# New order tables for the four engines of a graph-attention and expert kernel: early stages rearranged

### Which function is being tuned?

```python
def _L0_gnn_ref(h, adj, W, a, gamma, beta):
    Wh = jnp.matmul(h, W)
    s1 = jnp.einsum('bnf,f->bn', Wh, a1)
    s2 = jnp.einsum('bnf,f->bn', Wh, a2)
    e = s1[:, :, None] + s2[:, None, :]
    e = jnp.where(e > 0, e, ALPHA * e)
    e = jnp.where(adj > 0, e, NEG)
    attention = jax.nn.softmax(e, axis=2)
    h_prime = jnp.matmul(attention, Wh)
    ...                                   # layer norm with gamma, beta
    return jax.nn.gelu(hn, approximate=False)

def _L0_ffn_ref(x, gamma, beta, Wr, br, W1, b1, W2, b2):
    ...                                   # xn: layer norm of x
    logits = jnp.einsum('bsd,de->bse', xn, Wr) + br
    top_vals, top_idx = jax.lax.top_k(logits, K)     # K = 2 of E = 8
    w = jax.nn.softmax(top_vals, axis=-1)
    ...                                   # w_full: w spread over the 8 experts
    for e in range(E):
        h = jax.nn.gelu(jnp.einsum('bsd,dh->bsh', xn, W1[e]) + b1[e], approximate=False)
        y_e = jnp.einsum('bsh,hd->bsd', h, W2[e]) + b2[e]
        y = y + y_e * w_full[..., e, None]
    return y

x = x + _L0_gnn_ref(_layernorm(x, axis=-1), adj, ...)    # x: (128, 128, 128), adj the same
x = x + _L0_ffn_ref(_layernorm(x, axis=-1), ...)         # D = 128, H = 256
```

### Which lines change?

All four tables are rewritten; no operation of the computation and no wait is changed, and the number of `warm` transposes rises. On VectorE `mask.1` goes behind `scores.0` and `norm_stats.1`; `split_W1_lo.1` goes behind `ffn_norm.0`; `gates.0` goes ahead of `project.1`, with `normalise.2` ahead of it and `norm_stats.3` behind. On ScalarE `softmax.0` goes ahead of `mix.0`, `mix.1` and `turn_rows.0` go behind `ffn_norm.0`, and the last two `split_W1_hi` go among the first experts. On TensorE `turn_W.0` goes ahead of `node_scores.0`, `project.1` ahead of `up.0.0`, and `gatesT.0` and `bias_term.0` ahead of `down.0.1` and `up.0.2`. On GpSimd `split_b2.0` goes ahead of `ffn_norm.0`, and the last two `split_W1_lo` go behind `project.1` and `affine.1`. Later blocks change places here and there by one or two stages. The diff is cut to the first part of each table.

```diff
     "PE": """
-        warm.0 warm.0 warm.0 warm.0 warm.0 warm.0 warm.0 warm.0 warm.0 warm.0 node_scores.0 turn_W.0
-        warm.0 warm.0 warm.0 W_a.0 warm.0 warm.0 mix.0 warm.0 warm.0 scores.0 node_scores.1 gnn_rows.0
         warm.0 warm.0 warm.0 warm.0 warm.0 warm.0 warm.0 warm.0 warm.0 warm.0 warm.0 warm.0 warm.0
-        probT.0 warm.0 warm.0 warm.0 warm.0 warm.0 warm.0 project.0 mix.1 scores.1 warm.0 warm.0 warm.0
+        turn_W.0 node_scores.0 warm.0 warm.0 W_a.0 warm.0 warm.0 warm.0 mix.0 gnn_rows.0 scores.0 warm.0
         warm.0 warm.0 warm.0 warm.0 warm.0 warm.0 warm.0 warm.0 warm.0 warm.0 warm.0 warm.0 warm.0
-        warm.0 warm.0 warm.0 warm.0 turn_rows.0 warm.0 warm.0 warm.0 warm.0 warm.0 warm.0 warm.0 warm.0
-        warm.0 warm.0 warm.0 ffn_norm.0 warm.0 warm.0 warm.0 warm.0 warm.0 warm.0 warm.0 warm.0 warm.0
-        warm.0 warm.0 warm.0 warm.0 warm.0 probT.1 warm.0 warm.0 warm.0 warm.0 warm.0 logits.0 up.0.0
-        project.1 up.0.1 down.0.0 up.0.2 gatesT.0 down.0.1 bias_term.0 up.0.3 up.0.4 down.0.2 down.0.3
-        up.0.5 up.0.6 up.0.7 scores.2 ffn_norm.1 down.0.4 down.0.5 logits.1 up.1.0 down.0.6 down.0.7
-        probT.2 up.1.1 mix.2 up.1.2 project.2 down.1.0 gatesT.1 down.1.1 bias_term.1 up.1.3 up.1.4
-        up.1.5 scores.3 down.1.2 up.1.6 down.1.3 up.1.7 down.1.4 probT.3 down.1.5 mix.3 ffn_norm.2
...
+        warm.0 warm.0 warm.0 warm.0 warm.0 warm.0 probT.0 node_scores.1 warm.0 warm.0 project.0 warm.0
+        warm.0 warm.0 warm.0 warm.0 warm.0 warm.0 warm.0 warm.0 warm.0 mix.1 warm.0 warm.0 warm.0 warm.0
+        warm.0 warm.0 warm.0 warm.0 scores.1 warm.0 warm.0 warm.0 warm.0 warm.0 warm.0 warm.0 warm.0
+        warm.0 warm.0 warm.0 warm.0 warm.0 warm.0 warm.0 warm.0 warm.0 warm.0 warm.0 warm.0 warm.0
+        warm.0 ffn_norm.0 turn_rows.0 warm.0 probT.1 warm.0 warm.0 warm.0 warm.0 logits.0 warm.0 warm.0
+        warm.0 warm.0 warm.0 warm.0 warm.0 warm.0 warm.0 warm.0 project.1 up.0.0 warm.0 up.0.1 down.0.0
+        gatesT.0 bias_term.0 down.0.1 up.0.2 up.0.3 down.0.2 up.0.4 down.0.3 up.0.5 up.0.6 up.0.7
+        scores.2 ffn_norm.1 down.0.4 down.0.5 logits.1 up.1.0 down.0.6 probT.2 down.0.7 up.1.1 down.1.0
+        mix.2 gatesT.1 up.1.2 project.2 bias_term.1 down.1.1 up.1.3 up.1.4 up.1.5 scores.3 down.1.2
+        up.1.6 down.1.3 up.1.7 down.1.4 probT.3 down.1.5 mix.3 ffn_norm.2 down.1.6 down.1.7 logits.2
...
     "ACT": """
-        node_scores.0 turn_W.0 W_a.0 scores.0 mix.0 softmax.0 split_W1_hi.0 probT.0 node_scores.1
-        gnn_rows.0 split_W1_hi.1 split_W1_hi.2 affine.0 scores.1 split_W1_hi.3 mix.1 turn_rows.0
-        softmax.1 ffn_norm.0 probT.1 up.0.0 up.0.1 up.0.2 gatesT.0 affine.1 up.0.3 up.0.4 up.0.5 up.0.6
-        up.0.7 ffn_norm.1 softmax.2 up.1.0 probT.2 up.1.1 mix.2 gatesT.1 up.1.2 up.1.3 up.1.4 affine.2
...
+        turn_W.0 node_scores.0 W_a.0 scores.0 softmax.0 mix.0 probT.0 gnn_rows.0 split_W1_hi.0
+        split_W1_hi.1 node_scores.1 affine.0 scores.1 softmax.1 ffn_norm.0 turn_rows.0 probT.1 mix.1
+        up.0.0 up.0.1 gatesT.0 split_W1_hi.2 up.0.2 affine.1 split_W1_hi.3 up.0.3 up.0.4 up.0.5 up.0.6
+        up.0.7 ffn_norm.1 softmax.2 up.1.0 probT.2 up.1.1 mix.2 gatesT.1 up.1.2 up.1.3 up.1.4 up.1.5
+        affine.2 up.1.6 softmax.3 probT.3 up.1.7 mix.3 ffn_norm.2 up.2.0 up.2.1 up.2.2 up.2.3 gatesT.2
...
     "DVE": """
-        norm_stats.0 mask.0 node_scores.0 mask.1 scores.0 norm_stats.1 probT.0 split_W1_lo.0 project.0
-        node_scores.1 affine.0 split_W1_lo.1 ffn_stats.0 scores.1 ffn_norm.0 norm_stats.2 probT.1 logits.0
-        norm_stats.3 project.1 gates.0 affine.1 normalise.2 bias_term.0 down.0.0 down.0.1 ffn_stats.1 down.0.2
-        down.0.3 node_scores.2 ffn_norm.1 mask.2 scores.2 down.0.4 normalise.3 down.0.5 down.0.6 norm_stats.4
-        logits.1 down.0.7 gates.1 node_scores.3 probT.2 project.2 bias_term.1 down.1.0 mask.3 affine.2
...
+        norm_stats.0 mask.0 node_scores.0 scores.0 probT.0 norm_stats.1 mask.1 project.0 affine.0
+        split_W1_lo.0 node_scores.1 ffn_stats.0 scores.1 ffn_norm.0 split_W1_lo.1 probT.1 norm_stats.2
+        logits.0 normalise.2 gates.0 project.1 bias_term.0 affine.1 down.0.0 norm_stats.3 down.0.1
+        ffn_stats.1 node_scores.2 down.0.2 ffn_norm.1 mask.2 down.0.3 scores.2 down.0.4 normalise.3
+        down.0.5 mask.3 down.0.6 logits.1 probT.2 gates.1 norm_stats.4 down.0.7 node_scores.3
...
     "POOL": """
-        norm_stats.0 norm_stats.1 project.0 ffn_stats.0 split_W1_lo.2 split_W1_lo.3 ffn_norm.0 logits.0
-        split_b2.0 project.1 norm_stats.2 norm_stats.3 affine.1 normalise.2 ffn_stats.1 ffn_norm.1
-        normalise.3 logits.1 project.2 affine.2 norm_stats.4 ffn_stats.2 ffn_norm.2 normalise.4
...
+        norm_stats.0 project.0 norm_stats.1 ffn_stats.0 split_b2.0 ffn_norm.0 norm_stats.2 logits.0
+        normalise.2 project.1 split_W1_lo.2 affine.1 split_W1_lo.3 ffn_stats.1 norm_stats.3 ffn_norm.1
+        logits.1 normalise.3 project.2 affine.2 norm_stats.4 ffn_stats.2 ffn_norm.2 normalise.4 logits.2
+        project.3 affine.3 ffn_stats.3 ffn_norm.3 logits.3 project.4 affine.4 ffn_stats.4 ffn_norm.4
...
```

More of the change, by code:

```diff
@@ L56 @@
-        up.0.5 up.0.6 up.0.7 scores.2 ffn_norm.1 down.0.4 down.0.5 logits.1 up.1.0 down.0.6 down.0.7
-        probT.2 up.1.1 mix.2 up.1.2 project.2 down.1.0 gatesT.1 down.1.1 bias_term.1 up.1.3 up.1.4
-        up.1.5 scores.3 down.1.2 up.1.6 down.1.3 up.1.7 down.1.4 probT.3 down.1.5 mix.3 ffn_norm.2
-        down.1.6 down.1.7 project.3 up.2.0 logits.2 up.2.1 up.2.2 up.2.3 gatesT.2 up.2.4 bias_term.2
-        down.2.0 scores.4 down.2.1 up.2.5 down.2.2 down.2.3 probT.4 up.2.6 ffn_norm.3 up.2.7 down.2.4
@@ new lines @@
+        gatesT.0 bias_term.0 down.0.1 up.0.2 up.0.3 down.0.2 up.0.4 down.0.3 up.0.5 up.0.6 up.0.7
+        scores.2 ffn_norm.1 down.0.4 down.0.5 logits.1 up.1.0 down.0.6 probT.2 down.0.7 up.1.1 down.1.0
+        mix.2 gatesT.1 up.1.2 project.2 bias_term.1 down.1.1 up.1.3 up.1.4 up.1.5 scores.3 down.1.2
+        up.1.6 down.1.3 up.1.7 down.1.4 probT.3 down.1.5 mix.3 ffn_norm.2 down.1.6 down.1.7 logits.2
+        up.2.0 project.3 up.2.1 up.2.2 up.2.3 gatesT.2 down.2.0 bias_term.2 down.2.1 up.2.4 down.2.2
@@ L65 @@
+        up.2.5 scores.4 up.2.6 up.2.7 down.2.3 down.2.4 probT.4 ffn_norm.3 down.2.5 down.2.6 up.3.0
+        logits.3 mix.4 up.3.1 up.3.2 down.2.7 project.4 gatesT.3 down.3.0 bias_term.3 up.3.3 up.3.4
+        down.3.1 down.3.2 up.3.5 up.3.6 up.3.7 down.3.3 ffn_norm.4 down.3.4 down.3.5 up.4.0 logits.4
+        down.3.6 up.4.1 down.3.7 up.4.2 gatesT.4 down.4.0 bias_term.4 down.4.1 up.4.3 up.4.4 up.4.5
+        down.4.2 up.4.6 down.4.3 down.4.4 down.4.5 up.4.7 down.4.6 down.4.7
     """,
     "ACT": """
-        node_scores.0 turn_W.0 W_a.0 scores.0 mix.0 softmax.0 split_W1_hi.0 probT.0 node_scores.1
@@ L68 @@
-        gnn_rows.0 split_W1_hi.1 split_W1_hi.2 affine.0 scores.1 split_W1_hi.3 mix.1 turn_rows.0
-        softmax.1 ffn_norm.0 probT.1 up.0.0 up.0.1 up.0.2 gatesT.0 affine.1 up.0.3 up.0.4 up.0.5 up.0.6
-        up.0.7 ffn_norm.1 softmax.2 up.1.0 probT.2 up.1.1 mix.2 gatesT.1 up.1.2 up.1.3 up.1.4 affine.2
-        up.1.5 up.1.6 softmax.3 probT.3 up.1.7 ffn_norm.2 mix.3 up.2.0 up.2.1 up.2.2 up.2.3 gatesT.2
-        affine.3 up.2.4 softmax.4 up.2.5 up.2.6 ffn_norm.3 probT.4 mix.4 up.2.7 up.3.0 up.3.1 up.3.2
@@ L73 @@
-        gatesT.3 affine.4 up.3.3 up.3.4 up.3.5 up.3.6 up.3.7 ffn_norm.4 up.4.0 up.4.1 up.4.2 up.4.3
-        gatesT.4 up.4.4 up.4.5 up.4.6 up.4.7
+        turn_W.0 node_scores.0 W_a.0 scores.0 softmax.0 mix.0 probT.0 gnn_rows.0 split_W1_hi.0
+        split_W1_hi.1 node_scores.1 affine.0 scores.1 softmax.1 ffn_norm.0 turn_rows.0 probT.1 mix.1
+        up.0.0 up.0.1 gatesT.0 split_W1_hi.2 up.0.2 affine.1 split_W1_hi.3 up.0.3 up.0.4 up.0.5 up.0.6
+        up.0.7 ffn_norm.1 softmax.2 up.1.0 probT.2 up.1.1 mix.2 gatesT.1 up.1.2 up.1.3 up.1.4 up.1.5
@@ L75 @@
+        affine.2 up.1.6 softmax.3 probT.3 up.1.7 mix.3 ffn_norm.2 up.2.0 up.2.1 up.2.2 up.2.3 gatesT.2
+        affine.3 up.2.4 up.2.5 up.2.6 softmax.4 up.2.7 ffn_norm.3 probT.4 up.3.0 mix.4 up.3.1 up.3.2
+        gatesT.3 up.3.3 up.3.4 affine.4 up.3.5 up.3.6 up.3.7 ffn_norm.4 up.4.0 up.4.1 gatesT.4 up.4.2
+        up.4.3 up.4.4 up.4.5 up.4.6 up.4.7
     """,
     "DVE": """
-        norm_stats.0 mask.0 node_scores.0 mask.1 scores.0 norm_stats.1 probT.0 split_W1_lo.0 project.0
-        node_scores.1 affine.0 split_W1_lo.1 ffn_stats.0 scores.1 ffn_norm.0 norm_stats.2 probT.1 logits.0
@@ L79 @@
-        norm_stats.3 project.1 gates.0 affine.1 normalise.2 bias_term.0 down.0.0 down.0.1 ffn_stats.1 down.0.2
-        down.0.3 node_scores.2 ffn_norm.1 mask.2 scores.2 down.0.4 normalise.3 down.0.5 down.0.6 norm_stats.4
-        logits.1 down.0.7 gates.1 node_scores.3 probT.2 project.2 bias_term.1 down.1.0 mask.3 affine.2
-        down.1.1 scores.3 down.1.2 ffn_stats.2 down.1.3 down.1.4 ffn_norm.2 normalise.4 probT.3 down.1.5
```

(21 more changed lines are left out.)

### What does the profiler show before the change?

The page is one execution under the profiler, slowest core; times in us unless marked ns, Lnnn a source line. Parts: engine busy times, 40 slices in busy tenths (PEclk is TensorE's granted clock), DMA queues, the critical chain, the costliest instruction groups (busy, mean ns, idle before and its releaser), DMA issues.

```text
span 147.2 us, 3111 instructions; the slowest of 8 cores (145.8 to 147.2 us)
## 1 busy us (share of the span) xinstructions
PE 137.9 (94%) x1009; PEld 129.8 (88%) x1009; DVE 101.4 (69%) x458; ACT 84.3 (57%) x171; POOL 43.2 (29%) x77
## 2 busy tenths in 40 slices
PE   5986999399999999999999999999999999999991
PEld 5765989399999999999889989989989999999991
DVE  1257968998999999776898783394974546516643
ACT  2249998355896387792856884164093164165320
POOL 6304277874353215319330203020241021000000
PEclk9999999959999999999999999999999999999999
DMA  3688980000001000000010000000200000020001
GB/s 91 148 252 192 278 228 2 2 0 4 0 0 38 4 0 0 0 0 4 2 53 0 7 0 0 0 0 4 73 0 0 0 4 0 0 71 0 4 0 56
DMA packets 8920, 5.59 MB, mean 38 GB/s; under 512 B 948, under 2 KB 8392, under 8 KB 8904
## 3 DMA queue, kind: packets, MB, share of 16 engines
q1 hardware_dynamic: 8752, 5.33, 13.6%
q10 hardware_dynamic: 152, 0.07, 0.2%
HBM read 4.34 MB, written 1.05 MB: 37 GB/s over the span
## 4 chain that ended last, share of the span: by engine, by line
PE 68%; DVE 4%; issue 1%; DVEq 0%
PE y_bank L836 34%; PE hid_bank L868 9%; PE hid_bank L869 9%; PE hid_bank L874 9%; PE bank_c L954 2%; DVE acc L608 2%; PE bank_b L966 2%; PE bank_a L978 1%; PE bank_b L878 1%; PE bank_a L878 1%; DVE x_norm L614 1%; DVE mask L679 1%; PE bank_a L992 1%; DVE score L685 0%; PE bank_a L985 0%
## 5 line engine op out<-in xcount | busy, mean ns | idle before, releaser
L480 ACT ACTIVATE hid<-hid_bank,b_sb 128x384 f32<-128x384 f32 (+2 forms) x80 | 45.2, 602 | 33.9 <-PE hid_bank L874 26.8
L836 PE MATMUL y_bank<-W_sb,hid 128*128 128x128 f32 x504 | 61.1, 276 | 0.2 <-DVE acc L608 0.2
L836 PEld LDWEIGHTS y_bank<-W_sb,hid 128*128 128x128 f32 x504 | 59.7, 192 | 1.0 <-issue 0.4
L608 DVE SCALAR_TENSOR_TENSOR acc<-y_bank,gate,acc 128x128 f32<-128x128 f32 x126 | 36.1, 344 | 22.2 <-PE y_bank L836 21.9
L868 PE MATMUL hid_bank<-xn_hi,W_lo 128*128 128x384 f32 (+2 forms) x80 | 30.8, 385 | 0.0
L869 PE MATMUL hid_bank<-xn_hi,W_hi 128*128 128x384 f32 (+2 forms) x80 | 28.4, 356 | 0.0
L874 PE MATMUL hid_bank<-xn_lo,W_hi 128*128 128x384 f32 (+2 forms) x80 | 27.6, 355 | 0.0
L874 PEld LDWEIGHTS hid_bank<-xn_lo,W_hi 128*128 128x128 f32 x80 | 15.5, 195 | 1.5
L868 PEld LDWEIGHTS hid_bank<-xn_hi,W_lo 128*128 128x128 f32 x80 | 15.7, 196 | 1.2
L869 PEld LDWEIGHTS hid_bank<-xn_hi,W_hi 128*128 128x128 f32 x80 | 15.7, 196 | 0.9
L885 PE MATMUL hid_bank<-ident 128*128 128x128 f32 x86 | 12.2, 291 | 1.6 <-POOL ident L348 1.6
(11 more groups left out here) (135 smaller groups left out, 168.3 us busy)
## 6 DMA issues: line engine op xcount, KB each, us to landing
W_sb<-L_ffn_W_dram SPq DMA_DIRECT2D x4, 256.0 KB, 7.5
x_in<-x_dram SPq DMA_DIRECT2D x2, 256.0 KB, 7.5
adj_in<-adj_dram SPq DMA_DIRECT2D x2, 256.0 KB, 6.3
out_dram<-acc SPq DMA_DIRECT2D x2, 256.0 KB, 2.3
x_in<-x_dram SPq DMA_DIRECT2D x2, 192.0 KB, 5.9
adj_in<-adj_dram SPq DMA_DIRECT2D x2, 192.0 KB, 6.0
out_dram<-acc SPq DMA_DIRECT2D x2, 192.0 KB, 2.1
x_in<-x_dram SPq DMA_DIRECT2D x1, 128.0 KB, 3.0
```

What stands on the lines that cost most here:

```text
L480: a.activation(hid[e % NH][:, h, 0:tokens], hid_bank[m % NHB][:, 0:tokens], ACT.Gelu, bias=b1_sb[:, m:m + 1]).then_inc(act[m], 1)
L608: ins = v.scalar_tensor_tensor(acc[q][:, j, :], y[:, j * D:(j + 1) * D], gate[q][:, j, e:e + 1], acc[q][:, j, :], ALU.mult, ALU.add)
L836: ins = t.matmul(y[:, j * D:(j + 1) * D], hid[e % NH][:, h, cols], W2_sb[:, e * HH + h, :], start=(h == 0), stop=(h == HH - 1))
```

### How long did it take before?

| before | |
|---|---|
| time, median of 3 (lowest to highest) | 148.79 us (148.69 to 149.44) |
| time of the profiled execution | 148.91 us |
| its span on the slowest core (all cores) | 147.2 us (145.8 to 147.2) |
| mean granted clock, cores 0 to 7 | 1.000, 0.999, 1.000, 0.988, 0.988, 1.000, 0.988, 0.999 |
| span, cores 0 to 7 | 146.8, 145.8, 146.0, 147.2, 146.5, 146.3, 146.5, 146.3 us |
| busy: TensorE (PE), VectorE (DVE), ScalarE (ACT), GpSimd (POOL) | 94%, 69%, 57%, 29% |

### What happened to the run time?

Run time went up by 1.3%.

The kernel after takes 150.97 us against 148.80 us before, a ratio of 1.0132 (95% interval 1.0106 to 1.0158): slower, where 147.2 us had been forecast. (Executions in which one die ran at a lower clock are left out of this ratio.)

What follows compares the result with a forecast made beforehand. VectorE, not the clock, was taken to bound the stretch before TensorE's fixed work from about 42.5 us; saving 0.9 + 0.4 us plus a 0.33 us gap, 1.6 us in all, from 148.80 us gave 147.2 us, range 145.4 to 148.9.

Steps and rivals of the forecast that it cites:

- Up to the same addition VectorE has the same work, so what it saves is idle time: VectorE up to its additions at 41.8 us: unchanged work, idle time down 1.6 us (1.3 us plus a 0.33 us gap).
- Gates complete at about 25.5 us: Block 0's gates: complete at about 25.5 us instead of 28.56, through block 1's projection behind them and the earlier start.
- First scores 0.9 + 0.4 = 1.3 us sooner: Start of the kernel: 0.9 us from no longer waiting behind the mask, 0.4 us from the weights' projection.
- The 0.4 us of the weights' projection: Start of the kernel: projecting the weights ahead of the first transposes may give an estimated 0.4 us more.
- TensorE's 2.2 us wait for the gates mostly ends, and perhaps the slow clock: TensorE at block 0's gates: most of the 2.2 us wait ends, perhaps the halved clock; worth more, but behind VectorE.
- From about 42.5 us on TensorE never waits, so the rest is a fixed amount of work: TensorE from about 42.5 us: no waits, so the end comes a fixed amount of work after that state.
- The other side: Late GpSimd weight splits delay expert 4 or 6, or a later block's order opens a wait: about 150 us; slower 0.12.

### Why was the prediction wrong, and what made the kernel slower?

**The main cause** is where the change puts GpSimd's long operations. GpSimd multiplies the normalised rows of a block by two vectors (2.5 us for a block; "the products" below) and splits weights (1.3 us each). The change moved the products of blocks 2 and 3 beside the gates of blocks 0 and 1 on VectorE, and two weight splits from 19.0 to 21.5 us, where little stood in their way, to 30.1 to 35.0 us, beside `h_affine`, the last step of block 1's layer norm on VectorE. While GpSimd runs such an operation, some of VectorE's operations do not move on: `top_w`, a step of the gates on two numbers per partition, took 1.12 us instead of 0.16, `top_den`, another on three, 1.24 instead of 0.16, `h_affine` 1.71 instead of 0.87. VectorE's busy time rose from 101.4 to 106.5 us with the same 458 instructions. With the VectorE and TensorE tables of the change kept whole, and only GpSimd's products and splits (with the two ScalarE halves of the splits, and the split of the bias) set elsewhere, the kernel took 149.53 us, level with the kernel before on that chip (ratio 1.0005, 0.9975 to 1.0036), where the change has 1.0132. The largest single part was one swap: with block 3's products ahead of block 1's exponential, as they were before, the ratio was 1.0037 (1.0005 to 1.0069).

**Not all of it.** The time is that of the slowest core, and in the kernel before that is mostly one whose clock was halved for a stretch (in 39 of 47 executions). A core's median span was 146.4 us before and 148.95 us with the change, 2.55 us more. The one swap brought it to 147.85 us and all the moves together to 147.55 us, so 1.15 us of the 2.55 stayed. The profiled executions show where, as medians over the cores at full clock in the first row and over all eight in the second:

| | before | with the change | products and splits set elsewhere |
|---|---|---|---|
| from block 0's logits on VectorE to block 1's first expert on TensorE | 17.1 us | 18.55 us | 17.4 us |
| from there to the end | 107.0 us | 107.9 us | 107.3 us |

The rest lies ahead of block 0's logits: from ScalarE's part of the first scores to the logits on VectorE it took 14.0 us before, 14.25 us with the change and 14.7 us with the splits set early.

The Trainium skill, in "SBUF — State Buffer", section "Who interferes with whom", states that a VectorE instruction with two SBUF inputs contends with a GpSimd instruction that reads SBUF, that the pair of ports goes to whichever starts first for its whole instruction, and that instructions with at most one SBUF input outside the two-port modes do not contend. The trace agrees: `top_w`, with two SBUF inputs, ended at 26.23 us, with the first product, while with block 3's products moved ahead two additions with one input from PSUM and one from SBUF kept their 0.60 us, one wholly and one for its greater part beside the products. The same section lets `tensor_scalar` contend when it runs in a two-port mode; here a mask of 128x512 went from 0.41 to 1.20 us and `top_den` from 0.16 to 1.24 us beside the products. That it is a port and not another part of the chip, no run here shows by itself.

Point by point:

- **"Up to the same addition VectorE has the same work, so what it saves is idle time", 1.6 us.** This is the step that failed. The list of operations was the same, their durations were not: `top_w` 1.0 us, `picked` 1.0 us and `h_affine` 0.8 us longer, 2.8 us in all, against 0.7 us that the normalisation of block 2 had lost before, beside an addition on GpSimd (1.80 us against 1.11 after). So 2.1 us came in where 1.6 us should have gone out. From block 0's logits to block 1's, VectorE took 21.87 us against 21.38, although 1.0 us of statistics had moved behind them; its idle time there fell only from 1.4 to 0.9 us. Block 1's routing began at 44.22 us against 43.98 before.
- **Gates complete at about 25.5 us.** They came at 28.26 us, against 28.56 before. With block 2's products moved out of their way they were complete at 26.39 us, so some 1.9 us of the miss are the products and 0.9 us the estimate. With the gates put ahead of the normalisation on VectorE they were complete even at 25.75 us, and the kernel took 152.07 us: the products held back GpSimd's scale of block 1 instead, and the first expert's addition, which stands behind that block's affine on VectorE, came at 32.05 us, as in the kernel with the change (32.01). Part of that time was the clock: the cores that kept it whole had spans of 148.9 to 149.1 us, as with the change, the others up to 150.3 us.
- **First scores 0.9 + 0.4 = 1.3 us sooner.** They started at 8.94 instead of 9.42 us, 0.5 us sooner. The mask was indeed out of the way, as ScalarE's part became the last to come. The 0.4 us of the weights' projection was wrong in sign: its result arrived later, and the node scores were ready for VectorE at 7.90 instead of 7.62 us.
- **TensorE's 2.2 us wait for the gates mostly ends, and perhaps the slow clock.** It became 1.5 us, with 0.4 us more for ScalarE's copy of the gates; the granted clock still fell to 1.2 GHz (0.54 over 3.7 us of the profiled core), as before (0.54).
- **From about 42.5 us on TensorE never waits, so the rest is a fixed amount of work.** This held of the kernel before and was taken over for the one after. There TensorE waited 1.13 us for block 1's gates at 49.45 us. VectorE had completed them at 49.39 us instead of 47.63, held up by block 3's products.
- **The other side.** The weight splits on GpSimd were named as the danger, by a wait of expert 4 or 6 for them, or a wait opened in a later block, at about 150 us. The size was near. No expert waited for its weights; the splits did harm by what they ran beside, and the later wait is the one at block 1's gates.

**Rivals.** That TensorE's new table is at fault was tried twice. With block 1's gates' transpose behind the work that stood ahead of it before, the wait of 1.1 us for the gates went and waits of 0.6 and 0.15 us for VectorE's additions came (a core's median span 149.3 us against 148.95). With TensorE's old order of block 0's experts and gates as well, the kernel took 153.82 us: TensorE then waited for a weight split and a GELU that the other tables now have late. This shows that the old order does not fit them, and not what the new one costs. Moving block 2's products late, alone, gave no gain either (151.10 us): the gates and the first addition came 1.9 us sooner, and VectorE then waited 2.23 us for the products, since two weight splits stood ahead of them on GpSimd. Only with the splits in the early stretch as well did most of the loss of block 0 end (17.4 us in the table's first row, 18.5 us without that move).

**What stays open.** The 1.15 us that stayed are placed by the table, but no run tells which move of the new tables makes them. The splits and the bias split were moved together, so their shares in the 0.7 per cent that this gave (0.4 us of a core's median span) are not known apart. The products' lateness alone, put into the kernel before, cost 0.3 per cent (ratio 1.0033) and not the 0.95 that undoing it gives in the kernel after; the rest depends on the new tables around it, and on which of them was not found. That expert 0 starts at 23.89 instead of 22.42 us, now behind ten warm transposes and the projection of block 1, was only tested with other moves and is not priced. A GpSimd operation of the same length that reads no SBUF, in the products' place, was not run.

### What carries over to other kernels?

When a schedule moves work between engines' tables, price each VectorE operation beside what GpSimd will be doing at that time, not by its duration in the old trace: here a small operation on the critical chain took nearly the whole length of a GpSimd operation beside it. Put GpSimd's long reads where VectorE works from PSUM or waits for others, and keep them out of the stretches in which VectorE runs chains of small operations. And when one wait is removed and the time stays, look for what stands behind it on the same engine: here gates, scale and products shared one queue, and a wait that left one place came back at the next.

### What did the runs show of the hardware?

- Operations on 2 or 3 numbers per partition took 0.84 to 1.24 us on VectorE while GpSimd ran 128x512 products, and 0.16 us without. A reciprocal between two of them kept its 0.18 us.
- GpSimd's pair of products took 2.50 to 2.71 us in all of these runs. Where VectorE's operation had started first, GpSimd's was the longer one: a 128x512 `tensor_tensor` of the bias took 1.50 us from 18.91 us, in the kernel with the change, beside a weight split that VectorE had begun at 18.84 us (0.68 us), and 1.04 us in the kernel before, beside VectorE's layer-norm statistics.
- TensorE's granted clock was 0.54 from 30.5 to 34.2 us in the kernel after, behind a wait of 1.5 us, and 0.50 from 34.0 to 37.4 us with the gates put first, behind one of 2.6 us. With block 2's products late, where the longest wait near there was 0.6 us, it stayed at 1.00. But with the weight splits set early as well a wait of 1.6 us at the same place passed without such a stretch, and within one execution of the kernel before or after some cores show it and others do not. What it cost depended on what stood behind it: from block 0's logits to block 1's first expert, cores with and without the stretch took 17.6 and 17.1 us in the kernel before, 18.9 and 18.55 us in the kernel after, but 20.0 and 18.5 us with the gates put first.
